# Tokens two pairs ahead, selection spread over the period, products nine beats behind, one mask for four chunks

**Trace summary.** How to read it: one execution, slowest core, us unless ns; L and a number is a source line. 1 busy time by engine, 2 the same in 40 slices (tenths; PEclk the granted TensorE clock), 3 DMA queues, 4 the chain that set the end, 5 groups by cost and what they waited for, 6 DMA issues and landing times.

```text
span 14992.5 us, 347934 instructions
## 1 busy us (share of the span) xinstructions
PE 12951.5 (86%) x86304; PEld 9843.6 (66%) x86304; DVE 11510.5 (77%) x42816; ACT 10192.5 (68%) x24131; POOL 4434.2 (30%) x4138
## 2 busy tenths in 40 slices
PE   6888888888888888888888888888888888888888
PEld 4666666666666666666666666666666666666666
DVE  6877778778777787787877877778778787787775
ACT  4666666666766766666666666666666666666666
POOL 3223223232232322332323223232233232322322
PEclk9999999999999999999999999999999999999998
DMA  2222222222222222222222222222222222222221
GB/s 66 75 74 76 73 76 76 72 77 76 74 76 73 78 75 73 76 76 74 76 72 77 75 74 75 73 77 75 73 77 76 73 76 72 78 74 74 76 74 60
DMA packets 612411, 1113.71 MB, mean 74 GB/s; under 512 B 134096, under 2 KB 150992, under 8 KB 610384
## 3 DMA queue, kind: packets, MB, share of 16 engines
q1 hardware_dynamic: 461648, 816.40, 17.2%
q0 software_dynamic: 131072, 268.70, 6.7%
q10 hardware_dynamic: 17696, 4.46, 0.1%
HBM read 1084.90 MB, written 4.19 MB: 73 GB/s over the span
## 4 chain that ended last, share of the span: by engine, by line
PE 41%; DVE 25%; ACT 13%; DVEq 11%; issue 10%; ACTq 0%; another core or an unknown queue 0%; POOL 0%; POOLq 0%
PE p_d L1349 15%; ACT ew L1089 7%; DVE ew L872 6%; PE p_g L1389 5%; PE p_s L1337 4%; PE p_s L1338 4%; PE p_g L1315 2%; DVE rank_hot L857 2%; DVEq L860 2%; ACT prob L1176 2%; DVE sim L722 2%; DVE top_i L718 2%; PE p_x L1501 2%; PE p_x L1438 1%; ACT gath L1131 1%
## 5 line engine op out<-in xcount | busy, mean ns | idle before, releaser
L1089 ACT ACTIVATE ew<-p_s 128x512 f32<-128x512 f32 x12288 | 7048.8, 611 | 3550.7 <-PE p_s L1338 3305.4
L1349 PE MATMUL p_d<-ew,tab 128*128 128x256 f32 x24576 | 7710.9, 397 | 1285.2 <-DVE ew L872 812.9
L602 POOL DMA_INDIRECT gath<-in_table,idx x4096 | 4409.2, 1076 | 10401.3 <-PE p_s L1338 9967.0
L872 DVE SCALAR_TENSOR_TENSOR ew<-ew 128x512 f32<-128x512 f32 x6144 | 4176.3, 689 | 2892.2 <-ACT ew L1089 2506.5
L1349 PEld LDWEIGHTS p_d<-ew,tab 128*128 128x128 f32 x24576 | 3832.3, 197 | 1820.5 <-issue 1636.1
L1337 PE MATMUL p_s<-mov,rank_sel 128*128 128x256 f16 x12288 | 3420.7, 278 | 388.4 <-ACT ew L1089 375.9
L1338 PE MATMUL p_s<-mov,piece_sel 128*128 128x256 f16 x12288 | 3419.7, 278 | 0.0
L1338 PEld LDWEIGHTS p_s<-mov,piece_sel 128*128 128x128 f16 x12288 | 1223.9, 100 | 1033.4 <-issue 64.3
L1337 PEld LDWEIGHTS p_s<-mov,rank_sel 128*128 128x128 f16 x12288 | 1232.4, 100 | 1005.1 <-issue 714.5
L1131 ACT ACTIVATE gath<-gath,kv_w 128x128 f32<-128x128 f32 x4096 | 1446.9, 415 | 0.0
L1389 PE MATMUL p_g<-gath,ident 128*128 128x256 f32 x4096 | 974.2, 381 | 0.0
(11 more groups left out here) (232 smaller groups left out, 12547.9 us busy)
## 6 DMA issues: line engine op xcount, KB each, us to landing
tab<-in_dense_t SPq DMA_DIRECT2D x3072, 256.0 KB
gath<-in_table,idx POOLq DMA_INDIRECT x4096
xin<-in_x SPq DMA_DIRECT2D x64, 128.0 KB
out<-h_out ACTq DMA_DIRECT2D x64, 64.0 KB, 1.7
row_consts<-in_rows SPq DMA_DIRECT2D x1, 548.0 KB, 4.5
w_sb<-in_w SPq DMA_DIRECT2D x1, 512.0 KB, 7.3
w_sb<-in_w ACTq DMA_DIRECT2D x1, 256.0 KB, 5.7
gath<-in_wqpk_t SPq DMA_DIRECT2D x1, 256.0 KB, 6.7
```

The lines of the kernel that those rows point to most:

```text
L602: G.indirect_dma_start(out=gath[:, slot, k, :], out_offset=None, in_=table[:, :], in_offset=bass.IndirectOffsetOnAxis(ap=idx[pair.par][:, ...
L872: V.scalar_tensor_tensor(both[:, :, 2 * T:4 * T], both[:, :, 0:2 * T], CHOSEN, both[:, :, 2 * T:4 * T], ALU.is_gt, ALU.mult).then_inc(dens ...
L1089: A.activation(ew[:, c % EW_RING, :], p_s[c % PS_RING][:, :], ACT.Exp).then_inc(dense_e_ready, 1)
L1349: last = M(p_d[:, 0:2 * T], tab[:, u % TAB_RING, i, :], ew[:, c % EW_RING, 2 * T:4 * T], start=(k == 0), stop=(k == CHUNKS - 1))
```

**Old kernel.**

| what | value |
|---|---|
| time, median of 3 | 14958.83 us (14957.7 to 14970.89) |
| profiled execution: time / span | 14994.28 / 14992.5 us |
| busy PE / DVE / ACT / POOL | 86% / 77% / 68% / 30% of the span |
| granted TensorE clock, mean | 0.959 |
| DMA, mean | 74 GB/s |

**Reference program.**

```python
sim = jnp.einsum('pbnhd,pkhd->pbnhk', q, pk_keys)          # two sides, 8 heads, 64 subkeys
scores, idx = jax.lax.top_k(sim, 16)
index = idx[0][..., :, None] + 64 * idx[1][..., None, :]   # 16 x 16 candidates
score = scores[0][..., :, None] + scores[1][..., None, :]
final_scores, pk_idx = jax.lax.top_k(score, 16)
final_scores = jax.nn.softmax(final_scores)
k = jnp.einsum('bnhk,bnhkd->bnhd', kv_scores, keys_table[ind])
v = jnp.einsum('bnhk,bnhkd->bnhd', kv_scores, values_table[ind])
...
out = causal_attention(q, k, v) @ Wo
```

**Modification.** The tokens (`front`) of a pair are made two periods ahead and the selection (`select`, formerly the second half of `front`) one period ahead, spread in smaller pieces over beats 6 to 159. Products run 9 beats behind instead of 6 and half a beat after the sums of the same beat; `ew` has 12 slots instead of 8, and one mask instruction covers 4 chunks instead of 2. The rank maps hold each rank's count only on one side: the multiply acts on half of `rank_hot`, and the matmul that transposes it takes a scaled identity. The pieces of the scores are stored once instead of twice: two of the four layouts are built by matmuls on halves of the partitions (8 instead of 4 for that fill), and `below` is one instruction of 384 elements instead of six of 64. The order of the fills, the marks in the bank's order and the loads follow from that.

```diff
 LAYOUTS = 4
+MAP_OF = (1, 4, 3, 2)
 PER_LAYOUT = CHUNKS // LAYOUTS
 QUAD = 4
 QUADS = BEATS // QUAD
 TAB_RING = 4
-EW_RING = 8
+EW_RING = 12
 PS_RING = 3
 MASK_AT = 1.5
-LAG = 6
+LAG = 9
 RING = 4
-MOV_RING = 2
+MOV_RING = 2 + DENSE % 2
...
-TAIL_END = LAG + 3
-FRONT_AT = 2
-TOKENS_END = FRONT_AT + 0.17 * BEATS
-FRONT = spread(FRONT_AT, TOKENS_END,
+TAIL_END = LAG + 5
+SELECT_AT = 6
+SELECT_END = CHUNKS * (DENSE - 1) - 1
+SELECT_US = 63.0
+UNIT_US = 8.6
+
+
+def at_select(us):
+
+    return SELECT_AT + (SELECT_END - SELECT_AT) * us / SELECT_US
+
+
+def at_unit(u, us):
+    return at_select(UNIT_US * u + us)
+
+
+FRONT = spread(at_unit(3, 0) + 2, BEATS - 4,
                "xin_tr x2t conv stats mean dev var root1 h0 root2 xh1 gram gram_copy attn_m attn_m_copy attn0 h1 "
-               "root3 xh2 xh2_tr xh2_copy")
-PREP_AT = 10
-SELECT_END = CHUNKS * (DENSE - 1) + PREP_AT - 8
-
-
-def at_select(us):
-
-    return TOKENS_END + 5 + (SELECT_END - TOKENS_END - 5) * us / 66.0
-
-
-def at_unit(u, us):
-    return at_select(6.6 * u + us)
+               "root3 xh2 xh2_tr")
 
 
 def at_prep(d, beat):
 
-    return CHUNKS * ((d - 1) % DENSE) + PREP_AT + beat
-
-
-
-FILLS = ((2, 4), (4, 5), (0, 2))
-FILL_AT = (0, 2, 6)
+
+    return CHUNKS * ((d - 1) % DENSE) + LAG + beat
+
+
+
+FILLS = ((0, 1), (1, 3), (3, 5))
+FILL_AT = (0.25, 5.25, 7.25)
...
 def after_dense(d):
 
-    ready = CHUNKS * (d + 1) + LAG + 1
-    return ready, ready + 1
+    ready = CHUNKS * (d + 1) + LAG
+    return ready + 0.7, ready + 3.25
+
...
-def over_pairs(eng, front, prep, tail, back, weigh, sums, dense):
-
-
-
-    def period(own, before, ahead):
+def over_pairs(eng, front, select, prep, tail, back, weigh, sums, dense):
+
+
+
+    def period(own, before, ahead, later):
         chains = []
         if before is not None:
             chains.append(tail(before))
@@ -187,21 +201,25 @@
         if before is not None:
             chains.append(back(before))
         if ahead is not None:
-            chains.append(front(ahead))
+            chains.append(select(ahead))
+        if later is not None:
+            chains.append(front(later))
         if own is not None:
             chains += [weigh(own), sums(own), dense(own)]
         interleave(*chains)
 
     def numbered(n):
-        return Pair(n, n // 2, n % 2)
+        return Pair(n, n // 2, n % 2) if 0 <= n < PAIRS else None
 
     interleave(front(numbered(0)))
-    period(numbered(0), None, numbered(1))
-    with eng.Fori(0, PAIRS // 2 - 1) as it:
+    interleave(select(numbered(0)), front(numbered(1)))
+    period(numbered(0), None, numbered(1), numbered(2))
+    with eng.Fori(0, (PAIRS - 4) // 2) as it:
         for q in range(2):
-            period(Pair(2 * it + q + 1, it + q, 1 - q), Pair(2 * it + q, it, q), Pair(2 * it + q + 2, it + 1, q))
-    period(numbered(PAIRS - 1), numbered(PAIRS - 2), None)
-    period(None, numbered(PAIRS - 1), None)
+            period(Pair(2 * it + q + 1, it + q, 1 - q), Pair(2 * it + q, it, q), Pair(2 * it + q + 2, it + 1, q),
+                   Pair(2 * it + q + 3, it + q + 1, 1 - q))
+    for n in range(PAIRS - 3, PAIRS + 1):
+        period(numbered(n), numbered(n - 1), numbered(n + 1), numbered(n + 2))
...
+        def select(pair):
+            done = pair.n
+            count = pair.n + 1
             for u in range(4):
                 p, s = divmod(u, 2)
                 tops = top[:, s, HEADS * p:HEADS * p + HEADS, :]
                 tops_i = top_i[:, s, HEADS * p:HEADS * p + HEADS, :]
+                halves = below[:, :, :].rearrange("t d (b i) -> t d b i", b=2)
+                high, low = (pieces[pair.par][:, p, :, :, s, w, :] for w in range(2))
                 yield at_unit(u, 0)
                 hold(dve, sim_ready, 4 * done + u + 1)
                 for h in range(HEADS):
+                    if h == 4:
+                        yield at_unit(u, 0.5)
                     V.max(tops[:, h, 0:8], sim[:, u, h, :])
                 V_sync()
-                for d in range(DENSE):
-                    V.tensor_scalar(below[:, d, :], sim[:, u, GATHERED + d, :], tops[:, GATHERED + d, 0:1], FLOOR,
-                                    ALU.subtract, ALU.max)
+                yield at_unit(u, 1.1)
+                V.tensor_tensor(below[:, :, :], sim[:, u, GATHERED:HEADS, :],
+                                tops[:, GATHERED:HEADS, 0:1].to_broadcast([T, DENSE, SUBKEYS]), ALU.subtract)
+                for h in range(HEADS):
+                    if h in (2, 6):
+                        yield at_unit(u, 2.0 if h == 2 else 2.8)
+                    V.max_index(tops_i[:, h, 0:8], tops[:, h, 0:8], sim[:, u, h, :])
                 V_sync()
 
 
-                halves = below[:, :, :].rearrange("t d (b i) -> t d b i", b=2)
-                places = pieces[pair.par][:, p, :, :, :].rearrange("t d (b1 b0) (w e i) -> t d b1 b0 w e i", b1=2, w=2, e=2)
-                for other in range(2):
-                    high, low = (places[:, :, other, :, w, 0, :] if s == 0 else places[:, :, :, other, w, 1, :]
-                                 for w in range(2))
-                    V.tensor_copy(high, halves)
+                V.tensor_scalar(high, halves, FLOOR, None, ALU.max)
+                for h in range(HEADS):
+                    if h % 4 == 0:
+                        yield at_unit(u, 3.6 + 0.2 * h)
+                    V.match_replace(sim[:, u, h, :], tops[:, h, 0:8], sim[:, u, h, :], NEG)
                 V_sync()
-                for other in range(2):
-                    high, low = (places[:, :, other, :, w, 0, :] if s == 0 else places[:, :, :, other, w, 1, :]
-                                 for w in range(2))
-                    last = V.tensor_tensor(low, halves, high, ALU.subtract)
+                yield at_unit(u, 5.3)
+                last = V.scalar_tensor_tensor(low, halves, FLOOR, high, ALU.max, ALU.subtract)
                 if u == 3:
                     last.then_inc(pieces_ready, 1)
...
+            yield at_select(61.6)
+
+            with nc.allow_low_precision(reason="ranks are compared half a rank apart"):
+                V.tensor_tensor(rank_val[:, :, :, :], rank_n[:, :, :, None].to_broadcast([T, 2 * DENSE, TOPK, 2]),
+                                rank_inv[:, None, :, None].to_broadcast([T, 2 * DENSE, TOPK, 2]), ALU.mult)
...
-            for p in range(2):
-                yield at_prep(d, 3 * p - 6)
-                if p == 0 and positive(3 * DENSE * pair.n + 3 * d):
-                    dve.wait_ge(map_tr, 3 * DENSE * pair.n + 3 * d)
-                hot = rank_hot[p][:, :, :, :].rearrange("t r s (c i) -> t (r s) c i", i=2)
+            hots = [rank_hot[p][:, :, :, :].rearrange("t r s (c i) -> t r s c i", i=2) for p in range(2)]
+            for p in range(2):
+                yield at_prep(d, 2 * p - 9)
+                if p == 0 and positive(3 * DENSE * pair.n + 3 * d - 2):
+                    dve.wait_ge(map_tr, 3 * DENSE * pair.n + 3 * d - 2)
                 shape = [T, TOPK * SIDES, SUBKEYS // 2, 2]
-                g = DENSE * p + d
-                V.tensor_tensor(hot, iota_k[:, :].rearrange("t (c i) -> t c i", i=2)[:, None, :, :].to_broadcast(shape),
-                                rank_key[:, g, :, :, :].rearrange("t r s i -> t (r s) i")[:, :, None, :]
+                V.tensor_tensor(hots[p].rearrange("t r s c i -> t (r s) c i"),
+                                iota_k[:, :].rearrange("t (c i) -> t c i", i=2)[:, None, :, :].to_broadcast(shape),
+                                rank_key[:, DENSE * p + d, :, :, :].rearrange("t r s i -> t (r s) i")[:, :, None, :]
                                 .to_broadcast(shape), ALU.is_equal)
-                V_sync()
-                yield at_prep(d, 3 * p - 4.5)
-                V.tensor_tensor(hot, hot, rank_val[:, g, :, :, :].rearrange("t r s i -> t (r s) i")[:, :, None, :]
-                                .to_broadcast(shape), ALU.mult).then_inc(ranks_ready, 1)
+            V_sync()
+            for p in range(2):
+                yield at_prep(d, p - 5)
+                V.tensor_tensor(hots[p][:, :, 0, :, :], hots[p][:, :, 0, :, :],
+                                rank_val[:, DENSE * p + d, :, None, :].to_broadcast([T, TOPK, SUBKEYS // 2, 2]),
+                                ALU.mult).then_inc(ranks_ready, 1)
...
             dve.wait_ge(dense_e_ready, BEATS * pair.n + c + 1)
-            both = ew[:, (c - 1) % EW_RING:(c - 1) % EW_RING + 2, :]
-            V.scalar_tensor_tensor(both[:, :, 2 * T:4 * T], both[:, :, 0:2 * T], CHOSEN, both[:, :, 2 * T:4 * T],
+            four = ew[:, (c - 3) % EW_RING:(c - 3) % EW_RING + 4, :]
+            V.scalar_tensor_tensor(four[:, :, 2 * T:4 * T], four[:, :, 0:2 * T], CHOSEN, four[:, :, 2 * T:4 * T],
                                    ALU.is_gt, ALU.mult).then_inc(dense_w_ready, 1)
 
         def dense(pair):
-            for c in range(1, BEATS, 2):
+            for c in range(3, BEATS, 4):
                 if c + MASK_AT < BEATS:
```

(141 more changed lines are left out.)

67 lines of the change are left out of this document (37 added, 30 removed).

**Effect.** Run time went down by 6.0%.

The changed kernel takes 14068.44 us (median of four, 14062.01 to 14075.14) against 14958.26 us: the ratio is 0.9404, 95% interval 0.9388 to 0.942, so 890 us less. The page after: the busy times, and the chain that ended last, which answers to the earlier trace rows.

A forecast was written before the change was run, and what follows sets the result against it. The prediction took the beat as set by three engines in fixed order, none full. Savings of 540 us (VectorE work) and 100 (mask waits), less some 50 of costs, made about 590 us, so 14,370 us, range 13,750 to 14,850.

The forecast's parts named there:

- No engine is full where the change acts: Whole beat: TensorE has 41% of the chain, VectorE with its queue 36%; three engines in fixed order hold each other up.
- VectorE loses some 1,130 us of work: VectorE's masks 410 us less, rank maps' multiply some 450, `below` 134, pieces of the scores 132; a tenth of its busy time.
- A tenth less of VectorE's work takes a tenth off its 36% of the chain, 540 us: Whole kernel: a tenth less VectorE work, at its 36% of the chain, saves 0.36 x 0.10 x 14990 = 540 us.
- The longer lag returns some 100 us of TensorE's waits for masks: Products: masks get about 4.5 beats instead of 3.5; of 813 us of waits, another 100 may return.
- More matmuls and a longer start cost some 50 us: Rank maps and kernel start: more small matmuls and a longer start cost together some 50 us.
- The other side: Attention beats: long masks, tokens in the densest part and VectorE's queue waiting elsewhere give near 15,150 us; chance of slower 0.12.

**Why the prediction had the direction and the range right, and its sum wrong.**

Main cause: VectorE was all but full in parts of each pair's period of 192 beats, most of all in beats 48 to 80, and these went at its pace. There it was busy for 42.6 of 44.3 us before, in the mean of 57 periods, while TensorE (35.8 us) and ScalarE (29.2 us) had time to spare. The change both thinned that stretch by spreading the selection and cut VectorE's work: VectorE is then busy for 26.7 us there, and the beats take 32.6 us. These 11.7 us are most of the 14.2 us that a period lost. With the selection back at its old places the stretch takes 38.7 us, with three quarters of VectorE's old work back 33.7 us, and with both 42.4 us, so both together undo 9.8 of the 11.7 us.

Over the whole kernel the account is less complete. With both put back it takes 14565 us, 497 of the 890 us gained. Either alone gives back far less: 64 us for the work, 176 us for the places. Putting the shorter lag, the shorter ring and the smaller masks back as well adds 157 us (14722 us). The other 236 us lie in the tokens two pairs ahead, the order of the map fills, the half beat, the early copy and the quarter of VectorE's work not put back; putting the half beat and the copy back to what they were made the kernel slower than before the change (15292 us), so these are not told apart.

- *The kernel gets faster, by 590 us, to 14,370 us (range 13,750 to 14,850).* It took 14068 us: faster and inside the range, with a gain half as large again as forecast. That it fell inside the range is in part luck: the largest term, 540 us for VectorE's work, came out too large, and what the sum left out (the places, 176 us or more, and part of the 236 us not told apart) more than made up for it.
- *No engine is full where the change acts.* This premise failed. It is true of the means over the span (VectorE 77%), but in beats 48 to 80 VectorE was busy for 96% of the time.
- *VectorE loses some 1,130 us of work.* Right: its busy time fell by 1080 us. The masks fell from 4176 to 3757 us (forecast 410, measured 419), the rank maps' multiply from 936 to 525 (forecast 450, measured 411), and `below` from 276 to 142. The step behind it is that an instruction of twice the length costs less than two: a mask took 689 ns for 512 elements and 1223 ns for 1024, so 155 ns of each don't grow with the length. The Trainium skill, page "VectorE: DVE Perf Modes", section "The TRN2 errata — SBUF-src ops pay a fixed extra latency per instruction", has (N + 151)/0.96 ns for the fp32 addition of two tensors of N elements, which by estimate makes 691 and 1224 ns here. The trace agrees with 689 and 1223 ns, though a mask is another operation on two fp32 tensors. With three quarters of the work put back, where two short masks stood in a row, such a pair took 1.29 us, just 0.07 more than the long one, so the saving depends on what stands beside an instruction.
- *A tenth less of VectorE's work takes a tenth off its 36% of the chain, 540 us.* This step failed for the places that the change makes. By this rule the three quarters of the work that were put back, 806 us, would cost 380 us, by estimate (0.36 x 806 / 11510 x 14990). They cost 321 us where the selection is crowded, near the rule, and 64 us where it is spread. TensorE ran faster in the spread case and slower in the crowded one (its busy time fell by 172 us and rose by 81), so how much of the difference between 64 and 321 is the crowding and how much TensorE's clock is not told apart. A share of the chain over the whole span is a mean over stretches where VectorE sets the pace and stretches where it does not. In beats 48 to 80 of the old places, in a period near the mean, 4.34 us of work cost 4.21 us; in the same beats of the new places 2.84 us of work cost 1.04 us.
- *Spreading the selection* had no term in the sum at all, and this was the bigger fault. The old places cost 176 us with the lighter work and 433 us with the old work (14565 against 14133 us); TensorE's busy time rose by 48 and by 300 us with them, so part of the second number may be TensorE's lower clock. A table of busy time by stretch of the period, which the trace of before already gives, shows where VectorE was full. The Trainium skill, page "Perfetto Trace Analysis", section "Optimization Strategy", says that where a kernel has several regimes with a different most-contended engine in each, interleaving them may help. The trace agrees: before, VectorE was busy for 96% of beats 48 to 80 and for 52% of beats 160 to 192, and spreading its work over the period was worth 176 us or more.
- *The longer lag returns some 100 us of TensorE's waits for masks.* A little low: the shorter lag, with the shorter ring and the masks of before, cost 141 us when put back alone and 157 us beside the old places and the old work. The forecast gave a mask 4.5 beats until its first product; by the numbers in the code it is 5, since products also moved half a beat back. The waits themselves are no measure of it: with the old places and the old work, the old lag took them from 354 to 908 us, while the time rose by 157.
- *More matmuls and a longer start cost some 50 us.* No run prices this alone. There are 1,536 more matmuls, yet TensorE's busy time fell from 12951 to 12880 us, at a granted clock of 0.964 in place of 0.959, and the first exponent starts at 145.8 in place of 141.9 us.
- *The other side: the time ends near 15,150 us, as the tokens now meet the densest part of the attention and the long masks wait for four exponents.* It did not come. If the tokens cost anything there, it is small. Beats 80 to 160, where most of the tokens now lie, take 6.3 us a period more than before, against 20.6 us less in the rest. VectorE's work there stayed (75.2 and 75.6 us) and TensorE's rose from 71.4 to 79.4 us, so it is TensorE's added work that likely sets them back. TensorE's waits for masks fell from 813 to 255 us over the whole kernel, long masks or not.

**What to carry to other kernels.**

Cut a repeating period into stretches and read the busy share of each engine in each, before pricing a change by its share of the whole. In this kernel work taken from an engine was worth nearly its own time only where that engine was full: 4.34 us of work cost 4.21 us in a stretch where VectorE was busy for over 90% of the time, and 2.84 us cost 1.04 us in the same beats once they were thinned. Moving work out of a full stretch and cutting it there overlap, so they have to be priced together (176 us for the places and 64 us for the work alone, 497 us for both). Before two variants are compared, TensorE's busy time and granted clock have to be compared too: here they moved by as much as the effect in question. A total of the time that one engine waits for another is no price either: it rose by 554 us with the shorter lag, and the time by 157.

**What the runs showed of the hardware.**

Nothing in the durations was new: product, exponent and sum instructions take 397, 611 and 277 to 278 ns in both kernels. The mean granted TensorE clock was 0.959 before and 0.964 after, and lay between 0.945 and 0.979 in the runs without following their times: the old amount of work in the new places had 0.979 at 14133 us, the old places alone 0.957 at 14245 us. All executions of one variant agree in it within 0.005, so it goes with the program and not with the single execution. TensorE's busy time was 12708 us in the first of these two and 12927 us in the second, so differences between these kernels of the size of that (219 us) are not by themselves the cost of a part.
